# A retention layer and a ternary feed-forward layer in one kernel: sums of the output projection earlier in a turn, no ternary steps in the last turn, second-product weights a turn later

### What is the reference?

```python
x = x + layernorm(attn(layernorm(x)))     # 16 heads, chunked retention with decay,
                                          # rope on q and k, rms norm, gate, @ Wo
x = x + layernorm(ffn(layernorm(x)))
# ffn: bit_linear(h, w): activations rounded to 8 bits by their row's maximum,
#      weights rounded to -1, 0, 1 by the mean of |w| of the whole matrix
h = silu(depthwise_conv3(bit_linear(x, w1)))   # 1024 -> 4096
y = bit_linear(h, w2)                          # 4096 -> 1024
```

### What was edited?

The four parts of the output projection move from behind slots 7 to 10 to behind slots 6 to 9. VectorE's sums of it move from slot 10 to slot 9, ahead of the quantizing of block i-2, which moves to slot 10. The 64 ternary steps are spread over turns 8 to 30, not 8 to 31. The load of the second product's weights is issued in turn 32, behind the loads of the first quantized blocks of window 1, not at the end of turn 31.

```diff
-        if NB // 4 <= i:
-            r = spread(64, range(NB // 4, NB), i)
+        if NB // 4 <= i < NB - 1:
+            r = spread(64, range(NB // 4, NB - 1), i)
             st_ += [((c - r[0] + 0.5) / len(r), "tern", c) for c in r]
...
-            if i == NB - 1:
+            if i == NB:
+                for b in range(4, 4 + nlb_w[0]):
+                    load_xq(b)
                 s.wait_ge(t_pj, 12 * NB)
                 s.wait_ge(d_w8, 16 * 64)
                 s.dma_start(out=WBIG[:, 16384:32768],
                             in_=dwq[:, 16384:32768]).then_inc(d_w2f, 16)
-            if i == NB:
-                for b in range(4, 4 + nlb_w[0]):
-                    load_xq(b)
...
             if at:
                 kv(i, 0)
+            if wb:
+                wo(i - 1, 0)
             slot(i, 7)
             if at:
                 kv(i, 1)
             if wb:
-                wo(i - 1, 0)
+                wo(i - 1, 1)
...
             slot(i, 8)
             if wb:
-                wo(i - 1, 1)
+                wo(i - 1, 2)
...
             slot(i, 9)
             if wb:
-                wo(i - 1, 2)
+                wo(i - 1, 3)
...
             slot(i, 10)
-            if wb:
-                wo(i - 1, 3)
...
             slot(i, 9)
+            if wb:
+                b = i - 1
+                q = 17 * (b % 2)
+                v.wait_ge(t_wo, b + 1)
+                if b >= 2:
+                    v.wait_ge(a_ln2, b - 1)
+                v.bn_stats(SA2[:, q:q + 6], bank(5))
+                v.bn_stats(SA2[:, q + 6:q + 12], bank(6))
+                v.drain()
+                v.bn_aggr(SA2[:, q + 12:q + 14], SA2[:, q:q + 12]).then_inc(v_l2, 1)
+            slot(i, 10)
             if has(i - 2) and i < NB:
                 b = i - 2
                 q = 20 * (b % 2)
...
-            slot(i, 10)
-            if wb:
-                b = i - 1
-                q = 17 * (b % 2)
-                v.wait_ge(t_wo, b + 1)
-                if b >= 2:
-                    v.wait_ge(a_ln2, b - 1)
-                v.bn_stats(SA2[:, q:q + 6], bank(5))
-                v.bn_stats(SA2[:, q + 6:q + 12], bank(6))
-                v.drain()
-                v.bn_aggr(SA2[:, q + 12:q + 14], SA2[:, q:q + 12]).then_inc(v_l2, 1)
```

### Where does the old version spend its time?

The page is one execution under the profiler, slowest core; times in us unless marked ns, Lnnn a source line. Parts: engine busy times, 40 slices in busy tenths (PEclk is TensorE's granted clock), DMA queues, the critical chain, the costliest instruction groups (busy, mean ns, idle before and its releaser), DMA issues.

```text
span 2187.3 us, 37899 instructions; the slowest of 8 cores (2173.1 to 2187.3 us)
## 1 busy us (share of the span) xinstructions
PE 2033.6 (93%) x11906; PEld 1041.6 (48%) x11906; DVE 1662.5 (76%) x2409; ACT 1303.9 (60%) x1886; POOL 445.8 (20%) x592
## 2 busy tenths in 40 slices
PE   1899999899999999999996799899999999999997
PEld 0455555444445545555553444345454545454554
DVE  1367777777888898888977786778787877778874
ACT  0467787666666656666555665656556565555540
POOL 1123323232323233333322100000000000000102
PEclk8899999999999999999998899999999999999998
DMA  9955665655654545445453412022212111111223
GB/s 176 178 132 154 169 181 153 178 186 173 199 179 126 154 126 150 129 132 157 122 173 115 143 35 49 13 49 49 49 44 53 44 43 44 39 36 39 49 49 77
DMA packets 88194, 237.61 MB, mean 109 GB/s; under 512 B 9387, under 2 KB 17963, under 8 KB 87615
## 3 DMA queue, kind: packets, MB, share of 16 engines
q1 hardware_dynamic: 70447, 184.86, 26.3%
q0 software_dynamic: 17552, 50.34, 14.3%
HBM read 201.60 MB, written 50.34 MB: 115 GB/s over the span
## 4 chain that ended last, share of the span: by engine, by line
PE 66%; DVE 10%; DMA 7%; issue 6%; DVEq 5%; ACT 3%; POOL 2%; SPq 0%; POOLq 0%; ACTq 0%
PE PS L1227 20%; PE PS L1209 18%; PE PS L468 18%; PE PS L556 4%; DMA XS<-x 3%; DVEq L984 2%; DMA WBIG<-wv 2%; DVE R L833 2%; PE PS L541 2%; PE PS L507 1%; PE PS L513 1%; POOL SM L448 1%; DVE WT L866 1%; DVE SST L944 1%; ACT XS L719 1%
## 5 line engine op out<-in xcount | busy, mean ns | idle before, releaser
L468 PE MATMUL PS<-WBIG,R 128*128 128x512 bf16 x3072 | 731.1, 384 | 31.5 <-DMA WBIG<-wv 27.1
L1227 PE MATMUL PS<-WBIG 128*128 128x512 fp8e4 (+2 forms) x2112 | 495.4, 379 | 5.6 <-DVE WBIG L1341 5.5
L468 PEld LDWEIGHTS PS<-WBIG,R 128*128 128x128 bf16 x3072 | 291.5, 99 | 333.2 <-issue 46.2
L1256 ACT ACTIVATE R<-PS,CWB 128x510 f32<-128x510 f32 (+2 forms) x288 | 209.5, 727 | 213.3 <-PE PS L1209 213.2
L1227 PEld LDWEIGHTS PS<-WBIG 128*128 128x128 bf16 (+2 forms) x2112 | 224.1, 107 | 234.3 <-issue 11.9
L1311 DVE SCALAR_TENSOR_TENSOR R<-PS,CWB,R 128x510 f32<-128x510 f32 (+2 forms) x288 | 197.8, 687 | 180.7 <-ACT R L1256 180.2
L1209 PE MATMUL PS<-R,WBIG 128*128 128x512 bf16 (+2 forms) x1280 | 253.9, 344 | 17.7 <-DVE R L1335 17.6
L1209 PE MATMUL PS<-WST,WBIG 128*128 128x512 bf16 x1024 | 243.5, 382 | 1.7 <-DVE R L1335 1.7
L556 PE MATMUL PS<-WBIG,OGT 128*128 128x512 bf16 x1024 | 242.2, 379 | 0.8 <-ACT OO L678 0.8
L1335 DVE SCALAR_TENSOR_TENSOR R<-PS,CWB,R 128x510 f32<-128x510 f32 (+2 forms) x288 | 198.5, 689 | 17.4
L1268 ACT ACTIVATE WBIG<-R 128x510 bf16<-128x510 f32 (+2 forms) x288 | 165.8, 576 | 51.4 <-DVE R L1335 49.7
(11 more groups left out here) (128 smaller groups left out, 2806.2 us busy)
## 6 DMA issues: line engine op xcount, KB each, us to landing
WST<-w1t SPq DMA_DIRECT2D x64, 512.0 KB, 5.6
WST<-w2t SPq DMA_DIRECT2D x64, 512.0 KB, 5.0
R<-x SPq DMA_DIRECT2D x32, 512.0 KB, 6.2
XS<-x POOLq DMA_DIRECT2D x32, 512.0 KB, 7.0
x1s<-XS SPq DMA_DIRECT2D x32, 512.0 KB, 3.6
OO<-x1s POOLq DMA_DIRECT2D x24, 512.0 KB, 5.5
y<-OO SPq DMA_DIRECT2D x24, 512.0 KB, 2.6
R<-cq SPq DMA_DIRECT2D x32, 256.0 KB, 2.7
```

Source lines behind the costliest of these rows:

```text
L468: mm = t.matmul(bank(n % 3), XT[:, (b % 2) * D + c * 128: (b % 2) * D + (c + 1) * 128], W[:, c * wm + off:c * wm + off + 512], start=(c == ...
L1227: mm = t.matmul(obank(o)[0:m, hf * 512:(hf + 1) * 512], ych(w, c, 128 * j, 128 * j + m), W2F[:, c * 1024 + hf * 512: c * 1024 + (hf + 1) * ...
L1256: s.activation(A0[:, (st % 3) * 512:(st % 3) * 512 + n], hbank(st)[:, 1:n + 1], AF.Identity, scale=CW[:, k * 3 + 1:k * 3 + 2], bias=CB[:, ...
```

### How long did it take before?

| what | before |
|---|---|
| time, median of 3 | 2189.11 us |
| profiled execution, its own time | 2188.87 us |
| its span, slowest core | 2187.3 us |
| PE busy | 2033.6 us (93%) |
| DVE busy | 1662.5 us (76%) |
| ACT busy | 1303.9 us (60%) |
| PE busy in 1075 to 1110 us, of 35 | 34.75 us |
| PE busy in 1145 to 1180, 1180 to 1215 us, of 35 each | 22.12, 21.10 us |
| PE's waits for DVE's L1335 in 1145 to 1275 us | 18.3 us in 13 waits |
| granted clock in the same two stretches | 0.80, 0.91 |

### Did it help?

The edit hardly moved the run time (-0.48%).

The changed kernel takes 2177.36 us (2175.61 to 2180.9) against 2189.32 us; the ratio is 0.9952, interval 0.9939 to 0.9965: 12 us faster, inside the range.

A forecast was written before the change was run, and what follows sets the result against it. TensorE was taken as nearly full in the attention turns, waiting on the layer-norm write, and as waiting on VectorE in the last turn; 6 + 3 + 7.5 = 16 us off, less a little, gave 2174 us, range 2161 to 2188.

The forecast's parts named there:

- The mechanism in the attention turns: First layer-norm write: GpSimd works beside the quantizing, write starts some 3 us sooner; about 6 of 9.7 us back.
- two costs: Attention turns: VectorE may wait for the output projection's end; three ternary steps fall on the 23 other turns.
- The last turns: Around the last turns: 3 of ScalarE's 5.8 us wait for factors goes; three ternary steps, about 7.5 us, go.
- a little: Whole sum: 16 us off, less an unsized amount for shorter waits that return.
- The term for the load: Second-product weights, turn 32 into 33: ScalarE's 2.8 us wait returns one turn later, so zero.
- The strongest way to slower: Ternary steps and earlier projection cost 1 us in each of turns 8 to 30, turn 33's load 10 us: 2207 us.

The follow-up runs named there:

- new order alone: Kernel before with projection parts a slot earlier and sums ahead of the quantizing; ternary steps and load as before: 2176.06 us against 2191.16, ratio 0.9934.
- load put back: Changed kernel with the second-product weights loaded after turn 31 again: 2172.49 us, ratio 0.992 (0.9897 to 0.9944).

### Why was the prediction right in its sum, and which of its terms were not?

The main cause of the 12 us is that VectorE takes the sums of the output projection ahead of the quantizing. With the sums alone moved, the kernel ran at 0.9943 of the time before (0.9924 to 0.9961), and turns 8 to 31 were 13.4 us shorter (mean of the eight cores); with the projection alone moved it was slower, 1.0051 (1.0032 to 1.007), and those turns were 8.0 us longer. The other parts of the change nearly cancel: the ternary steps taken from the last turn gain, and the load of the second-product weights loses 7.1 us. The forecast was 2174 us and the measured time 2177.36. One term was wrong by 7 us; that the sum came as near as 3 us is partly luck, since the attention turns gave more than was forecast.

- **The mechanism in the attention turns was right.** The forecast said that GpSimd's three small operations would run beside the quantizing, and ScalarE's write of the normed block would start some 3 us sooner. ScalarE's waits for GpSimd at this write were 35.7 us in 17 turns before and none after, and the write started 2.5 us sooner in its turn.
- **Its size was a little small: 6 us forecast, 9.8 gained from turn 8 to 29, with 1.3 lost before turn 8.** The forecast started from the row of TensorE's waits for the write, 9.7 us on one core, and kept back 3.7 for two costs. The row was the right number: on the eight cores it was 9.4 us before and none after, and all of TensorE's waits in those turns fell by 8.5 us. The slowest core alone would have misled, since its idle time happened to fall by 15.6 us. Of the two costs, the wait of VectorE for the projection's end didn't grow (9.9 us in 7 waits before, 6.8 in 6 after), and the ternary steps put on the other turns took 1.3 to 2.9 us there with the new order.
- **The cost in the early turns was not named.** Turns 5 to 8, where TensorE is full, took 34.04 us in place of 33.65. That is the projection's move, not the sums': the transposes of slots 9 and 10 now follow each other, and the second waits 0.24 us for ScalarE's copy of the first. With the sums alone moved, five of the eight cores kept 33.65 us.
- **The last turns were right: 3 us forecast for the factors and 7.5 for the ternary steps.** With the load put back, the stretch from turn 31 to a fixed point in the feed-forward part (its 46th step) became 9.5 us shorter; with the ternary steps alone moved, 7.7; with the new order alone, 2.6, though the load met an add on five of the eight cores there and blurs it. That the ternary steps cost something in full turns was counted as "a little"; alone they gave back 4.9 us.
- **The term for the load was wrong: zero forecast, 7.1 us lost.** The forecast said that the wait which the load causes would return a turn later at the same size. It went by ScalarE's wait for a store, 2.8 us, on a core where the load had been issued 3.1 us behind the add of x onto the normed block and left that add alone (7.04 us). In turn 33 the load came 0.13 us behind the add on this core, and within 0.15 us of it on all. The add took 19.80 us, and VectorE, which runs in program order, stood 7.1 us in front of it with the taps of the feed-forward steps behind. With the load back after turn 31 the kernel took 2172.49 us, the wait was 1.9 us, and the same stretch was 7.1 us shorter than in the changed kernel. The wait that set the price was VectorE's for the add, which stood in no row that the forecast used.
- **The strongest way to slower did not come as a whole.** Half of it did: the load in turn 33 cost 7.1 us where 10 were named. The other half, 1 us more in each of turns 8 to 30, did not: those turns became shorter.

### What carries over to other kernels?

Where an engine in program order feeds a chain of small operations on another engine, put what starts the chain ahead of independent work, so that the chain runs beside it. Size the gain by the wait of the engine that sets the pace for that chain's result, over several cores: here the row was right, and one core's whole idle time was not. A large load moved to another turn is to be held against the small transfers issued there: the distance between the two issues and what stands behind the small one in program order set the price. Work spread off a tail is paid back in part by full turns: measure the net.

### What did the runs show of the hardware?

The time of GpSimd's three operations on 128 x 1 elements depends on what VectorE does beside them. The line of the power operation, min/median/max in ns, before:

```profile
L448 POOL TENSOR_TENSOR SM<-SM,NEGH x32: 567/1587/1590, 149.0 to 1233.8; 128x1 f32<-128x1 f32 x32
```

after:

```profile
L447 POOL TENSOR_TENSOR SM<-SM,NEGH x32: 567/567/569, 147.2 to 1209.4; 128x1 f32<-128x1 f32 x32
```

With the projection alone moved the median stays at 1587 ns, and with the sums alone moved it is 568: it goes with the sums' place. In the kernel before it was short up to turn 8 and in turns 31 and 32, and from turn 9 to 30 it took 1.59 us, but for three turns with 0.8 to 0.96. Its timeline (start us, us):

```profile
350.73 0.57 POOL L448 TENSOR_TENSOR SM<-SM,NEGH 128x1 f32<-128x1 f32 x1
386.26 0.57 POOL L448 TENSOR_TENSOR SM<-SM,NEGH 128x1 f32<-128x1 f32 x1
427.95 1.59 POOL L448 TENSOR_TENSOR SM<-SM,NEGH 128x1 f32<-128x1 f32 x1
466.87 1.59 POOL L448 TENSOR_TENSOR SM<-SM,NEGH 128x1 f32<-128x1 f32 x1
```

The spans of GpSimd are rough in a profile, but the starts agree: from the power to the operation behind it 1.76 us before (1060.43 to 1062.19) and 0.75 after (1073.98 to 1074.73). The three operations together took 2.81 us at their median before and 1.38 after. This was part of what the late write had cost; it adds nothing to the gain beyond that, since even 2.81 us from 1073.61 on would end before the quantizing does (1077.11). The Trainium skill, SBUF — State Buffer, section "SBUF: two separate sides", says that VectorE and GpSimd share one pair of ports as an exclusive lock: an operation of VectorE with two SBUF inputs, or in a mode that uses both ports, blocks a GpSimd operation that reads SBUF until it ends, if it started first. The trace fits this: the ternary step beside the slow power, from 1060.31 to 1061.59, reads two SBUF tensors, and the maximum search beside the fast one reads a single one. That the ternary steps make it long is shown by the turns without them and by the move; that a lock is the way they do it is the page's word and isn't shown here.

A 512 KB add through GpSimd's queue takes 7 us at its median. What a 4 MB load beside it does to it goes by the distance between the two issues, on all cores of the runs:

| load issued | add took, us | runs |
|---|---|---|
| 1.3 to 3.1 us behind the add | 5.3 to 8.1 | before, new order alone, projection alone |
| 0.13 to 0.56 us behind the add | 15.1 to 19.8 | before, changed, new order, sums, projection alone |
| 3.9 us ahead of the add | 11.4 to 14.2 | load put back |
| 6.7 us ahead of the add | 8.7 to 11.7 | ternary spread alone |

An add that had a start of 1.3 us was as fast as one without the load. The load itself took 15.5 us in the kernel before, 15.7 with the load put back and 19.5 in the changed kernel on the core shown.
